# The last layer's feed-forward, recurrent attention and feed-forward as one block of four passes by sequence

## What was changed

The stage list ends with one stage, `last_layers`, in place of the three. It is one block, in which SP loads the attention's weights at the start and stores the output as it comes. The two feed-forwards are done as four passes of two chunks: pass 0 the first feed-forward on sequence 0, pass 1 the first on sequence 1, pass 2 the second on sequence 0, pass 3 the second on sequence 1. The attention of sequence 0 is written into pass 1 and that of sequence 1 into pass 2: PE makes its products between the first hidden groups, sums quads of four steps after hidden groups 3 to 8 and makes its output products after groups 11 and 12; ACT and DVE do their parts beside. `NormQueue` replaces `ChunkNorm` for this stage: twelve normalisations in a fixed order, with the statistics in two halves so that they can stand between gates. The hidden groups have three banks in place of two. Steps, scan and states are of one sequence (S = 32 segments, in place of 64), `faded` has 16 slots in place of 4, the products of a sequence are 14, of which Silu ones come first. The hidden arrays hold two chunks in place of four. The first stage of the layer no longer has a fetching block ahead of it. The functions of the feed-forward and the attention are otherwise the same, with unit u = 2 x pass + chunk in place of the chunk.

```diff
-def last_ternary_ffn(core, area):
-    ternary_ffn(core, area, ending=True)
...
-def l3_attn(core, area):
...
+class NormQueue:
+    def __init__(self, core, source, out, eps, chunks):
+        self.core, self.source, self.out, self.eps, self.chunks = core, source, out, eps, chunks
+        (self.counted, self.merged, self.spread_ready, self.rstd_ready, self.normed, self.turned, self.taken) = (
+            core.sem(n) for n in ChunkNorm.NAMES)
...
+    def dve_count(self, dve, n, part):
+        core, nc = self.core, self.core.nc
+        tiles = self.tiles(n)
+        for i in tiles[2 * part:2 * part + 2]:
+            last = nc.vector.bn_stats(core.stats[:, i, :], self.source[:, i, :])
+        last.then_inc(self.counted.handle, 1)
+    def dve_spread(self, dve, n):
+        core, nc = self.core, self.core.nc
+        dve.wait_ge(*self.counted.at(2 * n + 2))
+        for i in self.tiles(n):
+            last = nc.vector.bn_aggr(core.moments[:, i, :], core.stats[:, i, :])
+        last.then_inc(self.merged.handle, 1)
+        dve.wait_ge(*self.merged.at(n + 1))
+        nc.vector.tensor_scalar(core.spread[:, self.span(n)], core.moments[:, self.span(n), 1], self.eps, None,
+                                ALU.add).then_inc(self.spread_ready.handle, 1)
...
+def last_layers(core, area):
...
+    w, r = core.weights(area, TERNARY), core.weights(1 - area, L3_ATTN)
+    M, PASSES, IN_PASS = TF_PARTS, 4, 2
+    UNITS, GROUPS = PASSES * IN_PASS, 4 * TF_PARTS
+    L, S, K = RA_STEP, RA_SEG // BATCH, 3
+    SEGS, SLOTS, QUAD = CHUNK // L, 16, 4
+    QUADS, SETS = L // QUAD, SLOTS // QUAD
...
+    there = core.sem("weights_a_arrived")
+    norm = NormQueue(core, x, y, 1e-5, [0, 1, 2, 3, 0, 1, 0, 1, 2, 3, 2, 3])
+    RUNS = [(name, i) for name in ("wk", "wv", "wq", "wb", "wfd", "wsd", "wg") for i in range(2)]
...
+        ha, hb = sb("hidden_a", [P, IN_PASS, M, CHUNK]), sb("hidden_b", [P, IN_PASS, M, CHUNK])
+        q, g = sb("ra_q", [P, SEQ]), sb("ra_g", [P, SEQ])
...
+        def group(p, step, i, m):
+            return p * GROUPS + (step * IN_PASS + i) * M + m
+        def hid_bank(n):
+            return psum[:, 4 + n % 3, :]
...
+        def pe_group(pe, p, step, i, m):
+            name, source = (("h1", ha), ("h2", hb))[step]
+            n = group(p, step, i, m)
+            if m == 0 and step == 0:
+                pe.wait_ge(*gated.at((p * IN_PASS + i + 1) * M))
+                if p and i == 0:
+                    pe.wait_ge(*added.at(p * IN_PASS))
+            elif m == 0:
+                pe.wait_ge(*acted.at(group(p, 0, i, M)))
+            if n >= 3:
+                pe.wait_ge(*acted.at(n - 2))
+            for e in range(M):
+                last = nc.tensor.matmul(hid_bank(n), w(name)[:, e * TF_HID + m * P:e * TF_HID + (m + 1) * P], source[:, i, e, :],
+                                        start=(e == 0), stop=(e == M - 1))
+            last.then_inc(hid.handle, 1)
...
+        def pe_product(pe, s, name, i):
+            n = made_by(s, name, i) - 1
+            c = IN_PASS * s + i
+            if n % len(RUNS) == 0:
+                pe.wait_ge(*there.at(16))
+                pe.wait_ge(*gated.at((IN_PASS * (s + 2)) * M - 1))
+                pe.wait_ge(*norm.taken.at(4 * s + 6))
+            elif n % len(RUNS) == 2:
+                pe.wait_ge(*gated.at((IN_PASS * (s + 2)) * M))
+            elif n % len(RUNS) >= 4:
+                pe.wait_ge(*taken.at(n - 3))
+            nc.tensor.matmul(product_bank(n), r(name), zt[:, c * CHUNK:(c + 1) * CHUNK], start=True, stop=True).then_inc(made.handle, 1)
...
+        def dve_step(dve, s, t):
+            n = s * L + t
+            if n >= SLOTS:
+                dve.wait_ge(*sums.at(n // QUAD - SETS + 1))
...
+            slot = faded[:, n % SLOTS]
...
+        def pe_quad(pe, s, qd):
+            n = s * QUADS + qd
+            pe.wait_ge(*faded_done.at((n + 1) * QUAD))
+            if qd >= 4:
+                pe.wait_ge(*sums_taken.at(n - 3))
+            else:
+                pe.wait_ge(*taken.at((s + 1) * len(RUNS)))
+            at = n * QUAD % SLOTS
...
+                last = nc.tensor.matmul(quad_bank(n), core.ident[:], faded[:, at:at + QUAD, a], start=(a == 0), stop=(a == 1))
...
+        STEPS_OF = [(step, i, m) for step in range(2) for i in range(IN_PASS) for m in range(M)]
+        FIRST = [(name, i) for name in ("wk", "wv", "wq", "wb") for i in range(2)]
+        PRODUCTS_AFTER = {0: [(name, i) for name in ("wfd", "wsd") for i in range(2)], 1: [("wg", 0), ("wg", 1)]}
+        QUADS_AFTER = {3: (0, 1), 4: (2,), 5: (3, 4), 6: (5,), 7: (6,), 8: (7,)}
+        OUT_AFTER = {11: 0, 12: 1}
...
             @block.sync
+            def _(sp):
+                sp.dma_start(core.areas[1 - area][:, 0:core.blobs["L3_attn"].shape[1]], core.blobs["L3_attn"]).then_inc(there.handle, 16)
+                for u in range(2 * IN_PASS, UNITS):
+                    c = chunk_of(u)
+                    b, at = c * CHUNK // SEQ, c * CHUNK % SEQ
+                    sp.wait_ge(*added.at(u + 1))
+                    sp.dma_start(core.out[b, at:at + CHUNK, :].rearrange("(i p) d -> p i d", p=P), x[:, c * PER_CHUNK:(c + 1) * PER_CHUNK, :]
+                                 ).then_inc(stored.handle, 16)
...
             @block.tensor
             def _(pe):
+                norm.pe_turn(pe, 0, turn_bank(0))
+                norm.pe_turn(pe, 1, turn_bank(1))
+                pe_up(pe, 0)
+                norm.pe_turn(pe, 2, turn_bank(2))
+                pe_up(pe, 1)
+                pe.wait_ge(*norm.taken.at(3))
+                norm.pe_turn(pe, 3, turn_bank(3))
+                for step, i, m in STEPS_OF:
+                    pe_group(pe, 0, step, i, m)
+                pe_down(pe, 0)
+                pe_down(pe, 1)
+                for p in range(1, 3):
+                    s = p - 1
+                    pe_up(pe, 2 * p)
+                    norm.pe_turn(pe, 4 * p, turn_bank(4 * p))
+                    pe_up(pe, 2 * p + 1)
+                    pe.wait_ge(*norm.taken.at(4 * p + 1))
+                    norm.pe_turn(pe, 4 * p + 1, turn_bank(4 * p + 1))
+                    for name, i in FIRST:
+                        pe_product(pe, s, name, i)
+                    for at, (step, i, m) in enumerate(STEPS_OF):
+                        pe_group(pe, p, step, i, m)
+                        for name, c in PRODUCTS_AFTER.get(at, ()):
+                            pe_product(pe, s, name, c)
+                        for qd in QUADS_AFTER.get(at, ()):
+                            pe_quad(pe, s, qd)
+                        if at in OUT_AFTER:
+                            pe_out(pe, s, OUT_AFTER[at])
+                    norm.pe_turn(pe, 4 * p + 2, turn_bank(4 * p + 2))
+                    pe_down(pe, 2 * p)
+                    norm.pe_turn(pe, 4 * p + 3, turn_bank(4 * p + 3))
+                    pe_down(pe, 2 * p + 1)
+                pe_up(pe, 6)
+                pe_up(pe, 7)
+                for step, i, m in STEPS_OF:
+                    pe_group(pe, 3, step, i, m)
+                pe_down(pe, 6)
+                pe_down(pe, 7)
...
             @block.scalar
             def _(act):
+                load_silu()
+                norm.act_take(act, 0, turn_bank(0))
+                norm.act_take(act, 1, turn_bank(1))
+                act_silu(act, 0)
+                norm.act_take(act, 2, turn_bank(2))
+                act_silu(act, 1)
+                norm.act_take(act, 3, turn_bank(3))
+                for step, i, m in STEPS_OF:
+                    act_gelu(act, 0, step, i, m)
+                for p in range(1, 3):
+                    s = p - 1
+                    load_silu()
+                    act_silu(act, 2 * p)
+                    norm.act_take(act, 4 * p, turn_bank(4 * p))
+                    act_silu(act, 2 * p + 1)
+                    norm.act_take(act, 4 * p + 1, turn_bank(4 * p + 1))
+                    for name, i in RUNS:
+                        act_product(act, s, name, i)
+                    for at, (step, i, m) in enumerate(STEPS_OF):
+                        act_gelu(act, p, step, i, m)
+                        for qd in QUADS_AFTER.get(at, ()):
+                            act_quad(act, s, qd)
+                    norm.act_take(act, 4 * p + 2, turn_bank(4 * p + 2))
+                    norm.act_take(act, 4 * p + 3, turn_bank(4 * p + 3))
+                load_silu()
+                act_silu(act, 6)
+                act_silu(act, 7)
+                for step, i, m in STEPS_OF:
+                    act_gelu(act, 3, step, i, m)
...
             @block.vector
             def _(dve):
+                norm.dve_normalise(dve, 1)
                 norm.dve_stats(dve, 2)
                 norm.dve_stats(dve, 3)
                 norm.dve_normalise(dve, 2)
+                for m in range(M):
+                    dve_gate(dve, 0, m)
                 norm.dve_normalise(dve, 3)
+                for m in range(M):
+                    dve_gate(dve, 1, m)
```

(49 more changed lines are left out.)

366 lines of the change are left out of this document (189 added, 177 removed).

## The program it belongs to

```python
x = x + 0.5 * ffn(layernorm(x)); x = x + attn(layernorm(x)); x = x + 0.5 * ffn(layernorm(x))

# ffn: hidden width 512, ternary weights W times a scale s for each output
h = silu(x @ W1.T * s1) * (x @ W2.T * s2)
h = gelu(h @ H1.T * t1)
h = gelu(h @ H2.T * t2)
return h @ W3.T * s3

# attn: for each sequence from zero states, per feature, token by token
q, k, v = silu(x @ Wq.T), silu(x @ Wk.T), silu(x @ Wv.T)
beta, fd, sd = sigmoid(x @ Wb.T), sigmoid(x @ Wfd.T + bfd), sigmoid(x @ Wsd.T + bsd)
def step(Sf, Ss):
    Sf, Ss = Sf * fd, Ss * sd
    o = 0.5 * q * (Sf + Ss)
    Sf, Ss = Sf + beta * k * v, Ss + beta * k * v
    return Sf + 0.05 * Ss, Ss + 0.05 * Sf
return (o * sigmoid(x @ Wg.T)) @ Wo.T
```

## The kernel as it stood

| | us |
|---|---|
| median of three runs | 2455.22 |
| lowest, highest run | 2454.57, 2463.8 |
| the profiled execution's own time | 2459.77 |
| its span, first to last instruction | 2457.9 |
| last layer: first feed-forward begins | 2021.7 |
| its attention begins | 2185.5 |
| its second feed-forward begins | 2292.9 |

### Profiler output for the unedited kernel

One profiled execution on the slowest core, in us unless ns is written; L12 is line 12 of the kernel. 1 busy time (PEld: TensorE's weight loads), 2 busy tenths in 40 slices (PEclk: granted clock), 3 DMA queues, 4 the chain that ended last, 5 costly groups with the idle time before them and its releaser, 6 DMA issues. The chain is left out here.

```text
span 2457.9 us, 40214 instructions
## 1 busy us (share of the span) xinstructions
PE 2130.2 (87%) x15567; PEld 1170.8 (48%) x15567; DVE 1529.1 (62%) x2855; ACT 1188.6 (48%) x2099; POOL 519.0 (21%) x836
## 2 busy tenths in 40 slices
PE   6988997896988997999799999899669669994799
PEld 3665665573665665445122222245447444442345
DVE  7986986557986986204788888320686782029600
ACT  4774773354764773312387777521336533142221
POOL 4321331213332330001634432000113100000000
PEclk9999999897999999999699999999789789999799
DMA  3000000001000000000211111000002100000000
GB/s 139 4 6 3 4 5 8 2 3 49 4 6 3 4 5 29 1 1 27 81 45 50 50 36 33 11 0 1 5 1 41 51 9 1 1 0 0 1 0 18
DMA packets 47681, 45.16 MB, mean 18 GB/s; under 512 B 33027, under 2 KB 37827, under 8 KB 46723
## 3 DMA queue, kind: packets, MB, share of 16 engines
q1 hardware_dynamic: 38386, 34.90, 4.6%
q0 software_dynamic: 9104, 7.68, 1.2%
HBM read 34.18 MB, written 4.46 MB: 16 GB/s over the span
## 5 line engine op out<-in xcount | busy, mean ns | idle before, releaser
L2321 DVE TENSOR_REDUCE fa_top<-psum 128x1 f32<-128x1024 f32 x256 | 299.5, 1219 | 46.6 <-PE psum L2220 46.6
L2297 ACT ACTIVATE fa_prob<-psum 128x512 f32<-128x512 f32 x512 | 275.2, 597 | 95.4 <-PE psum L2262 95.0
L549 DVE TENSOR_TENSOR scaled<-psum,area_b 128x512 f32<-128x512 f32 x16 | 11.1, 692 | 443.3 <-PE psum L518 443.3
L508 PE MATMUL psum<-hidden_b,area_b 128*128 128x512 f32 x512 | 221.7, 592 | 0.0
L508 PE MATMUL psum<-hidden_a,area_b 128*128 128x512 f32 x512 | 220.4, 592 | 0.0
L773 POOL TENSOR_TENSOR turn_a<-turn_a,turn_b 128x1024 f32<-128x1024 f32 x64 | 151.2, 2362 | 286.8 <-DVE turn_b L991 286.8
L2188 POOL DMA_DIRECT2D area_a<-fa_parts_dram x240 | 133.7, 560 | 139.6 <-issue 139.3
L2262 PE MATMUL psum<-fa_stack_q,fa_stack_k 74*128 74x512 bf16 x512 | 158.7, 393 | 4.6 <-ACT fa_prob L2297 2.0
L790 PE MATMUL psum<-area_a,zt 128*128 128x512 f32 x256 | 134.9, 651 | 24.3 <-ACT k_t L922 14.3
L508 PEld LDWEIGHTS psum<-hidden_a,area_b 128*128 128x128 f32 x512 | 97.3, 190 | 122.5 <-issue 122.5
L508 PEld LDWEIGHTS psum<-hidden_b,area_b 128*128 128x128 f32 x512 | 96.6, 190 | 118.1 <-issue 118.1
(11 more groups left out here) (375 smaller groups left out, 4435.0 us busy)
## 6 DMA issues: line engine op xcount, KB each, us to landing
area_b<-in_L_ffn SPq DMA_DIRECT2D x2, 2888.0 KB, 9.6
fa_stack_q<-fa_parts_dram SPq DMA_DIRECT2D x144, 32.0 KB
fa_stack_k<-fa_parts_dram SPq DMA_DIRECT2D x144, 32.0 KB
area_a<-fa_parts_dram POOLq DMA_DIRECT2D x120, 32.0 KB, 2.3
fa_parts_dram<-fa_prob SPq DMA_DIRECT2D x12, 256.0 KB, 2.7
area_a<-in_L_ffn SPq DMA_DIRECT2D x1, 2482.0 KB, 18.0
moved_halves<-y SPq DMA_DIRECT2D x16, 127.0 KB
area_a<-fa_parts_dram POOLq DMA_DIRECT2D x120, 16.0 KB, 2.2
```

The lines of the kernel that those rows point to most:

```text
L508: last = nc.tensor.matmul(psum[:, 4 + n % 2, :], w(name)[:, k * TF_HID + m * P:k * TF_HID + (m + 1) * P], source[:, c, k, :], start=(k == ...
L2297: nc.scalar.activation(prob[:, (2 * s + j) % RING, half * CHUNK:(half + 1) * CHUNK], slot_bank("scores", n), ACT.Exp, scale=float(D) ** -0 ...
L2321: nc.vector.tensor_reduce(top[:, g % 2, j, t:t + 1], psum[:, 2 * j:2 * j + 2, :].rearrange("p a n -> p (a n)"), AX.X, ALU.max, negate=True ...
```

## Expected

PE bound the feed-forwards, mostly a serial DVE chain the attention; 75.4 of 432.1 us lacked full-pace PE work. Walking PE's order through four passes gave a span 64.8 us shorter: 2455.22 - 64.8 = 2390.5 us, range 2384 to 2405.

## Measured

The edit saved 2.6% of the run time.

The changed kernel took 2391.07 us, the median of four runs from 2389.29 to 2399.13, against 2454.89 us for the kernel before. The ratio is 0.9736, with a 95% interval from 0.9715 to 0.9757. The forecast was 2390.5 within 2384 to 2405. The profiled execution took 2391.73 us and its span is 2389.9, which is 68.0 less than the span before. Not all of that is the change's: the last addition to x ahead of the changed stage started at 2019.22 before and starts at 2017.10 after, so 2.1 us came from earlier stages. From that addition's start to the end of the span it took 438.7 us before and takes 372.8 now: 65.9 less, where 64.8 was forecast.

What follows compares the result with a forecast made beforehand.

Steps and rivals of the forecast that it cites:

- Start: Start of the changed stage: dropping the separate weight-fetching block takes off 0.9 us, bounds 0.3 and 1.0.
- D0: End of pass 0, after 54.9 us of matmuls and 7.1 of downs, forecast at 2105.2.
- Up products beside adds and norms: Two chunks' up products at a pass's start, with DVE's adds and norms between gates: 15.0 us, bounds 14.6 and 16.5.
- Seam: Between up products and first attention product: 1.65 us, PE idling 1.2 us until ACT copies the turned chunk.
- Middle passes: Passes 1 and 2, attention beside hidden groups: 103.7 us each, PE waiting for nobody inside the pass.
- DVE: Half-width attention steps in the middle passes: 1.07 us each, outputs ready 3 us before PE wants them.
- ACT: First Gelu of a middle pass, after a 1.28 us table load, ends before group 3 needs it: 0.5 us cover.
- Pass 3 and tail: Last pass of 14.3, 54.9 and 7.1 us, then the unchanged end, 4.16 us after the last PE record.
- (a): Rival: PE's clock falls in the seams, two falls costing about 2 us each, 2395 us; chance 0.12.
- (c): Rival: PE runs at the lower clock within the passes, about 2563 us if half its work did; chance 0.02.
- (b): Rival: the attention's chain of steps and scan paces PE in the middle passes, 2423 us; chance 0.10.
- (d): Rival: a misread wait keeps the attention from overlapping, only block ends are saved, 2454 us; chance 0.02.

Runs made afterwards that it cites:

- The independent dose of 192: Changed kernel plus one independent 128x192 VectorE instruction ahead of each of the 32 steps; 2389.36 us.
- the cheap step: Changed kernel without each step's state mix and key addition, the last addition alone staying; 2392.58 us.
- the works apart: Changed kernel with all attention products, quads and outputs ahead of the 16 hidden groups in both middle passes; 2477.63 us, 1.0077 of the kernel before.
- the dose of 0.26 within the chain: Changed kernel plus one 128x192 VectorE instruction on the states in place in each step, so the step chain waits for it; 2400.55 us.
- the runs with 512 elements: Changed kernel plus one independent 128x512 VectorE instruction ahead of each of the 32 steps; 2394.32 us.

## Looking back

### Why the prediction was right, step by step

- **Start.** The gap at the stage's start fell from 1.78 to 0.70 us: 1.08 saved, forecast 0.9 and at most 1.0. One block went, with the issue of the fetch's DMA in it. An empty one costs 0.53, so half of the saving is the block and the rest belongs to that issue or its wake, which wasn't tried by itself. From the last addition to D0 it was 86.0 us in the forecast and 86.2 in the trace. On the trace's clock D0 is 2103.27 for 2105.2, and that difference is the 2.1 us of the earlier stages.
- **Up products beside adds and norms.** Forecast 15.0 (14.6 to 16.5), measured 14.40 (2103.27 to 2117.67). Here the step failed in size: the norm pieces did find room between the gates, and the 0.4 for contention was nothing. The measured 14.40 lies under my lower bound of 14.6, and this is most of what a pass was short.
- **Seam.** 1.51 us from U to the first product for 1.65; idle 0.91 for 1.2, with ACT's copy as releaser, as told.
- **Middle passes.** 103.06 and 103.07 for 103.7. The independent dose of 192 and the cheap step, which left both passes as they were, show that the steps don't set this length; the timeline, with 0.91 us of idle time in a pass, that it is PE's sum of records plus the seam.
- **DVE.** The steps began at U + 16.9 (forecast 16.5), and their end came at 51.4 for 50.7, the outputs at 62.8 for 62.0. Slack 2.3 for 3 us in pass 1. The period was sized at 1.07 with 1.10 as bound: pass 1 had 1.08, but pass 2 had (2272.1 - 2237.6) / 31 = 1.11, outside the bound, and its slack was 1.3 us. It cost nothing, as the law says; at 1.15 it would have begun to.
- **ACT.** Cover of 0.7 us for 0.5, and gone in the run with two banks. The price expected for that run was missed, since I had counted a wait as its length alone. The loads took 1.28 us again, and the first Gelu began 0.02 us behind the one at 2138.95. The Trainium skill's 2.7 us (ScalarE: Activation LUTs, What ACT_TABLE_LOAD costs) counts a drain with the load; no such time stands behind this load or ahead of it, and PE has no wait at group 3.
- **Pass 3 and tail.** 80.5 us from D2 to the end of the span, forecast 80.5. From the first statistics at 2018.50 to PE's last record at 2385.78 there are now 367.3 us, so of the 75.4 in which PE did no work at full pace 10.6 are left (forecast some 10).
- **Rivals.** (a) and (c): the clock stayed at 1.00 from 2041.2 to the end, through cut groups, quads and cycling banks. The changed kernel is no test of the rule on idles between groups, since PE idles 0.91 us in a whole pass. The runs that have such idles, between quads that cycle through four banks, go both ways: before, after 14 waits of up to 1.6 us, the clock stayed at 1.00, but with the works apart, at waits of 1.25 to 2.91 us, four quads in a row took 2.92, 1.56, 1.64 and 2.93 us, so there it did swing. The Trainium skill, TensorE: Matmul & The Clock Gate, section A second HAM failure mode: psum-queue depth-cycling, tells of such swings from a bf16 kernel; the prediction's "doesn't agree" holds for the step stretch of before and not for that run. In the passes of the other runs the lower level came only where PE had waited 2.69 us and more. (b): from 1.15 us a step. (d): the run with the works apart shows what it would be, 2478, worse than the 2454 I wrote: two attentions of 66.6 and 67.7 us cost more than one stage of 107.4.
- **The sum.** Against the profiled spans 64.8 stood for 68.0, of which 65.9 are the change's; between the medians it was 63.8. That the median fell within 0.6 us of the forecast is partly luck: 2.1 us of earlier stages and 1.1 of terms too high on one side, and on the other the 4.6 us by which the profiled execution of before lay above its median (2459.77 for 2455.22), where that of after lay only 0.7 above.

### What to carry to other kernels

When an engine runs its instructions in order and another stage's chain is to run beside it, write the timetable of both from the end of the last common event and read off the slack at each place where the first one consumes: here 2.0 us at quad 4 and 2.3 at the first output in pass 1, and a us less at both in pass 2, were the whole reserve. A dose measures that slack, but it has to be read by the period that the trace shows and not by its own length: beside the chain a dose of 0.25 us lengthened the period by 0.02, within it one of 0.26 by 0.30. A price for a wait is its length only while the clock holds: here 2.69 us of waiting cost 4.55. And a stage's first norms belong in the idle time of the stage before, if it has any: here they were worth some 5.8 us.

### What the runs showed of the hardware that was not expected

- VectorE starts an independent instruction before the one ahead of it has ended in the records, by 0.08 to 0.09 us, while a dependent one starts 0.03 to 0.04 after it. In pass 1 a recorded 0.25 us cost the chain 0.02 a step, one of 0.42 cost 0.17, and the dose of 0.26 within the chain cost 0.30. The 0.02 is a mean: steps 0 to 15 went from 1.05 to 1.09 us, the later ones stayed at 1.11.
- A float32 tensor_scalar from SBUF took 253 ns on 128x192 and 419 on 128x512, 0.52 ns an element; the step's two-operand instruction on 128x192 took 357 and one on 128x512 took 691, 1.04 ns an element. I had priced the doses by the second kind. The Trainium skill, VectorE: DVE Perf Modes, section The perf-mode tier table, has float32 single-source operations between SBUF tiles at twice the rate of those with two tensors; the trace agrees.
- A wait that is already met seems to cost time too. Steps 0 to 15 of pass 1 have a period of 1.05 us and the later ones of 1.11; the code gives the later ones one wait more (for the slot). Two successive starts of each kind, from the changed kernel:

```profile
2149.16 0.36 DVE L3713 TENSOR_TENSOR ra_faded<-ra_states,ra_decay_gates 128x192 f32<-128x192 f32 x1
...
2150.21 0.36 DVE L3713 TENSOR_TENSOR ra_faded<-ra_states,ra_decay_gates 128x192 f32<-128x192 f32 x1
...
2151.32 0.36 DVE L3713 TENSOR_TENSOR ra_faded<-ra_states,ra_decay_gates 128x192 f32<-128x192 f32 x1
2152.44 0.36 DVE L3713 TENSOR_TENSOR ra_faded<-ra_states,ra_decay_gates 128x192 f32<-128x192 f32 x1
```

  With eight slots the change to 1.12 came at step 8 instead, and in pass 2, where every step has that wait, the period is 1.11 from the first step on; both fit. That the wait is the cause was not tried by itself. It is also why pass 2 has the longer mean period and the smaller slack.
- After PE's waits of 1.60 and 1.98 us (the runs with 512 elements and with eight slots) the granted clock stayed 1.00; after 2.69 us the next 16 records took 1.70 us longer, and after 4.09 us the next 12 took 2.6 longer. The length of the last wait doesn't settle it: with the works apart a quad behind a wait of 2.91 us took 1.64 us and one behind a wait of 1.25 us took 2.92.
